# The down products of the first feed-forward: experts weighed per token by VectorE while they are added to the residual

**Profiler page.** How to read it: one execution, slowest core, us unless ns; L and a number is a source line. 1 busy time by engine, 2 the same in 40 slices (tenths; PEclk the granted TensorE clock), 3 DMA queues, 4 the chain that set the end, 5 groups by cost and what they waited for, 6 DMA issues and landing times.

```text
span 411.7 us, 6399 instructions
## 1 busy us (share of the span) xinstructions
PE 366.4 (89%) x2297; PEld 194.5 (47%) x2298; DVE 268.3 (65%) x562; ACT 233.4 (57%) x682; POOL 69.8 (17%) x118
## 2 busy tenths in 40 slices
PE   3797998998997999999768989998889999999996
PEld 2345655685664833577443673542222223322644
DVE  3559986746983227746575776598778888762452
ACT  2257688845784275310456856316778787788320
POOL 6023280001100020002127011003310004300020
PEclk9999999999999999999998999999999999999999
DMA  7940000000000000000000001820057000000000
GB/s 195 269 95 2 2 0 2 0 2 2 1 2 0 2 0 0 2 0 2 1 1 2 0 2 45 222 41 2 1 165 144 2 1 3 1 2 0 2 26 25
DMA packets 15422, 13.02 MB, mean 32 GB/s; under 512 B 3520, under 2 KB 13983, under 8 KB 15391
## 3 DMA queue, kind: packets, MB, share of 16 engines
q1 hardware_dynamic: 14830, 11.72, 11.5%
q10 hardware_dynamic: 561, 0.90, 0.8%
HBM read 8.88 MB, written 3.67 MB: 30 GB/s over the span
## 4 chain that ended last, share of the span: by engine, by line
PE 62%; DVE 16%; ACT 13%; DMA 3%; issue 3%; POOL 2%; SPq 1%; ACTq 0%; DVEq 0%
PE pT L370 6%; PE pC L689 6%; PE pS L579 5%; PE pC L421 5%; PE pS L408 4%; ACT PT L1008 4%; ACT PT L888 4%; PE pC L453 4%; PE pS L681 3%; PE pT L752 3%; DVE nm L1130 3%; PE pT L440 2%; PE pC L383 2%; PE pT L521 2%; PE pC L460 2%
## 5 line engine op out<-in xcount | busy, mean ns | idle before, releaser
L1375 DVE TENSOR_REDUCE mx<-pS 128x2 f32<-128x1024 f32 x64 | 75.9, 1218 | 19.4 <-PE pS L681 19.0
L888 ACT ACTIVATE PT<-pS,nm 128x154 f32<-128x154 f32 x136 | 51.7, 423 | 10.2 <-DVE nm L1130 10.2
L1008 ACT ACTIVATE PT<-pT 128x512 f32<-128x512 f32 x82 | 46.6, 611 | 6.6 <-PE pT L752 4.7
L1130 DVE TENSOR_REDUCE nm<-pS 128x4 f32<-128x616 f32 x48 | 37.6, 794 | 10.9 <-PE pS L408 10.9
L408 PE MATMUL pS<-space 64*128 64x154 f32 x384 | 33.9, 298 | 4.9 <-ACT PT L888 3.4
L689 PE MATMUL pC<-PT,space 128*32 128x512 f32 x256 | 34.1, 605 | 2.0 <-ACT PT L1008 1.9
L1480 POOL TENSOR_SCALAR ve<-mv 128x4 f32<-128x4 f32 x10 | 2.3, 230 | 195.6 <-DVE mv L1068 195.6
L408 PEld LDWEIGHTS pS<-space 64*128 64x128 f32 x384 | 27.9, 187 | 9.8 <-ACT PT L888 3.7
L681 PE MATMUL pS<-space 48*128 48x512 bf16 x128 | 29.7, 382 | 1.7 <-DVE mx L1375 0.9
L888 ACT ACTIVATION_READ_ACCUMULATOR PT<-pS,nm 128x1 f32 x136 | 30.7, 225 | 0.0
L1008 ACT ACTIVATE PT<-pC 128x512 f32<-128x512 f32 x46 | 28.1, 610 | 4.6 <-PE pC L752 3.4
(11 more groups left out here) (246 smaller groups left out, 655.0 us busy)
## 6 DMA issues: line engine op xcount, KB each, us to landing
space<-parts_scratch SPq DMA_DIRECT2D x8, 288.0 KB, 6.4
parts_scratch<-space SPq DMA_DIRECT2D x4, 384.0 KB, 2.7
parts_scratch<-space SPq DMA_DIRECT2D x4, 256.0 KB, 3.1
space<-parts_scratch SPq DMA_DIRECT2D x8, 96.0 KB, 2.3
x<-in_x_dram SPq DMA_DIRECT2D x2, 256.0 KB, 4.7
space<-in_L_xattn_Wq_dram SPq DMA_DIRECT2D x1, 512.0 KB, 5.6
space<-in_L_xattn_Wo_dram SPq DMA_DIRECT2D x1, 512.0 KB, 6.1
space<-in_L_ffn_up_w_dram SPq DMA_DIRECT2D x1, 512.0 KB, 6.0
```

The costliest lines, as they stand in the source:

```text
L888: last = A.activation(pq(n, u, q).rearrange("p (i k e) -> p i k e", i=2, e=2)[:, j // 2, :, j % 2], ps[:, c:c + T], ACT.Exp, bias=nm[:, u ...
L1008: A.activation(PT[:, 4 * kt + j, :], ps[:, :], ACT.Exp, scale=SSCALE)\
L1130: V.tensor_reduce(nm[:, u % 2, q, :], ps[:, :].rearrange("p (e k) -> p e k", e=2)[:, :, 0:2 * T].rearrange("p e (i k) -> p i e k", i=2), A ...
L1375: V.tensor_reduce(mx[:, u % 2, k // 2, j:j + 2], ps[:, :].rearrange("p (i k) -> p i k", i=2), AX.X, ALU.max).then_inc(freed(("ss", u, k)), 1)
```

**Old kernel.**

| | us |
|---|---|
| median of 3 runs | 415.2 |
| lowest, highest | 414.68, 415.28 |
| the profiled execution, its own time | 413.46 |
| its span, first to last instruction | 411.7 |
| TensorE busy | 366.4 (89%) |
| VectorE busy | 268.3 (65%) |
| ScalarE busy | 233.4 (57%) |
| GpSimd busy | 69.8 (17%) |
| mean granted clock of TensorE | 0.992 |

**Computes.**

```python
def _L0_ffn_ref(x, gate_w, up_w, up_b, down_w, down_b, sh_up_w, sh_up_b, sh_down_w, sh_down_b):
    xf = x.reshape(-1, d)
    shared = jax.nn.silu(x @ sh_up_w + sh_up_b) @ sh_down_w + sh_down_b
    logits = xf @ gate_w.T
    scores = jax.nn.softmax(logits, axis=-1)
    topk_w, topk_i = jax.lax.top_k(scores, TOP_K)
    topk_w = topk_w / (topk_w.sum(axis=-1, keepdims=True) + 1e-20)
    comb = (jax.nn.one_hot(topk_i, NUM_EXPERTS, dtype=xf.dtype) * topk_w[..., None]).sum(axis=1)
    h = jnp.einsum('nd,edh->neh', xf, up_w) + up_b
    h = jax.nn.silu(h)
    ye = jnp.einsum('neh,ehd->ned', h, down_w) + down_b
    y = jnp.einsum('ned,ne->nd', ye, comb).reshape(b, s, d)
    return y + shared

x = x + _L0_xattn_ref(_layernorm(x), ctx_768, ...)
x = x + _L0_ffn_ref(_layernorm(x), ...)
x = x + _L1_xattn_ref(_layernorm(x), ctx_768, ...)
x = x + _L1_ffn_ref(_layernorm(x), ...)
```

**Change tried.** The shares are no longer broadcast. TensorE multiplies the unweighed hidden values of each expert with its down weights into half of a buffer of ring S (`expert`, two experts to a buffer). There the tokens are on the partitions, and VectorE forms x = product * share + x with one `scalar_tensor_tensor` for each token tile, the share being a scalar per partition: four for each expert, 64 in all. The weighed down bias and the shared expert (`shared_down`, 16 matmuls in ring C) are copied to SBUF by ScalarE, and GpSimd adds them to x (`add_shared`) before VectorE's first sum of the row. The order around this stage changes as well: the shares' transposes of row 0 stand between the eighth and ninth up product of row 1; the statistics of row 1 stand ahead of the first maximum of the next stage, and two maxima are taken in a row; ScalarE runs one exponential on a small tile whose result nobody reads, after its last copy of the stage; in the second layer's unit 0 the values stand ahead of xT and the queries of unit 2.

```diff
@@ -204,6 +204,8 @@
         m.used = xa[0].words - B * wide_v
         VS = [m.take(wide_v) for _ in range(B)]
         VS = [v.rearrange("p (q h d) -> p q h d", q=QT, h=HS) for v in VS]
+        shared_out = spare[:, 0:B * S].rearrange("p (b s) -> p b s", b=B)
+        unread = sb("unread", [P, 1])
         m = Room(spare)
         OS = m.take(2 * S).rearrange("p (i s) -> p i s", i=2)
         On = m.take(QT * HS * DS).rearrange("p (q h d) -> p q h d", q=QT, h=HS)
...
@@ -493,10 +499,13 @@
                     turn(u)
                     scores(a, u + 1, 2)
                     scores(a, u + 1, 3)
+                    if (n, u) == (1, 0):
+                        values(u)
                     if u + 2 < len(uu) and uu[u + 2][1] == 0:
                         xt(2 * n, uu[u + 2][0])
                     queries(a, u + 2)
-                    values(u)
+                    if (n, u) != (1, 0):
+                        values(u)
                 if n == 0:
                     keysT(xa[1])
                     project(a, len(uu) - 1)
@@ -526,58 +535,64 @@
                         last = mm(ps[:, S * i:S * (i + 1)], w, xT[:, b, :], start=True, stop=True)
                 last.then_inc(full(("up", n, b, e)), 1)
 
+            def share_rows(b):
+                pe.wait_ge(comb_ready, b + 1)
+                ps = claim("C", ("combT", b))
+                for q in range(QT):
+                    last = tr(ps[0:E, q * P:(q + 1) * P], comb[:, b, q, :], ident[:, :])
+                last.then_inc(full(("combT", b)), 1)
+
+            def shared_down(b):
+                ps = claim("C", ("sh", b))
+                pe.wait_ge(W["dnw"], 48)
+                taken(pe, ("combT", b))
+                for q in range(QT):
+                    mm(ps[:, q * D:(q + 1) * D], combT[:, b, q * P:(q + 1) * P], dnb[:, :], start=(q == 0),
+                       stop=False, skip_group_check=True)
+                taken(pe, ("up", 0, b, E))
+                for q in range(QT):
+                    last = mm(ps[:, q * D:(q + 1) * D], hidden(0, b)[:, E, q * P:(q + 1) * P], dnw[:, E, :],
+                              start=False, stop=True, skip_group_check=True)
+                last.then_inc(full(("sh", b)), 1)
+
+            def expert(b, e):
+                if e % 2 == 0:
+                    claim("S", ("de", b, e // 2))
+                    taken(pe, ("up", 0, b, e + 1))
+                ps = BANK[at[("de", b, e // 2)][0]]
+                for q in range(QT):
+                    c0 = S * (e % 2) + q * D
+                    last = mm(ps[:, c0:c0 + D], hidden(0, b)[:, e, q * P:(q + 1) * P], dnw[:, e, :],
+                              start=True, stop=True)
+                last.then_inc(full(("de", b, e // 2)) if e % 2 else halved, 1)
+
...
@@ -590,26 +605,22 @@
                             context_values(xa[1], r, (0, 2))
                     for e in range(E + 1):
                         up(0, b, e)
-                weight_rows(0, 0)
-                weights(0, 0, 0)
-                weights(0, 0, 1)
-                for b in range(B):
-                    downs(0, b, -2)
-                    downs(0, b, -1)
-                    for e in range(E):
-                        downs(0, b, e)
-                        if b == 0 and e == 3:
-                            weight_rows(0, 1)
-                        if e + 2 < E:
-                            weights(0, b, e + 2)
-                        elif b == 0:
-                            weights(0, 1, e + 2 - E)
-                        if b == 1 and e == 4:
-                            xt(2, 0)
-                        if b == 1 and e == 5:
-                            queries(xa[1], 0)
                         if b == 1 and e == 7:
-                            scores(xa[1], 0, 0)
+                            share_rows(0)
+                shared_down(0)
+                for e in range(E):
+                    expert(0, e)
+                    if e == 3:
+                        share_rows(1)
+                    if e == 5:
+                        shared_down(1)
+                for e in range(E):
+                    expert(1, e)
+                    if e == 3:
+                        xt(2, 0)
+                    if e == 5:
+                        queries(xa[1], 0)
+                scores(xa[1], 0, 0)
 
             def ffn1_first(u, kt):
                 u -= len(units[2]) - 3
@@ -908,12 +919,15 @@
                     exponentials(u + 1, 2, 3)
                     if ahead == u + 1:
                         xt(3, 0)
-                    queries(a, u + 2)
+                    if (n, u) != (1, 0):
+                        queries(a, u + 2)
                     exponentials(u + 1, 3, 4)
                     if ahead == u + 1:
                         self_in(0)
                     outputs(u, 0)
                     outputs(u, 1)
+                    if (n, u) == (1, 0):
+                        queries(a, u + 2)
                 if n == 0:
                     keysT(xa[1])
 
@@ -930,12 +944,17 @@
                     A.activation(hidden(n, b)[:, 2 * e:2 * e + 2, :].rearrange("p e s -> p (e s)"), ps[:, :],
                                  ACT.Relu).then_inc(freed(("up", n, b, e)), 1)
 
+            def share_rows(b):
+                ps = filled(act, ("combT", b))
+                cp(combT[:, b, :], ps[0:E, :]).then_inc(freed(("combT", b)), 1)
+
+            def shared_down(b):
+                ps = filled(act, ("sh", b))
+                cp(shared_out[:, b, :], ps[:, :]).then_inc(freed(("sh", b)), 1)
+
             def weight_rows(n, b):
                 ps = filled(act, ("cT", n, b))
                 cp(cT[:, b, :], ps[0:3 * E, 0:256].bitcast(BF16)).then_inc(freed(("cT", n, b)), 1)
-                if n == 0:
-                    ps = filled(act, ("combT", b))
-                    cp(combT[:, b, :], ps[0:E, :]).then_inc(freed(("combT", b)), 1)
 
             def ffn0():
                 for b in range(B):
@@ -945,8 +964,12 @@
                         gate(0, 1)
                     for e in range(E + 1):
                         up(0, b, e)
-                weight_rows(0, 0)
-                weight_rows(0, 1)
+                        if b == 1 and e == 7:
+                            share_rows(0)
+                shared_down(0)
+                share_rows(1)
+                shared_down(1)
+                A.activation(unread[:, :], mhalf[:, 0:1], ACT.Exp)
                 queries(xa[1], 0)
 
             def ffn1_first(u, kt):
@@ -1171,7 +1194,7 @@
                     divide(0, 2)
                     divide(0, 3)
                 else:
-                    maxima(a, 0, 1, 3)
+                    maxima(a, 0, 2, 3)
                     divide(0, 0)
                     queries(a, 1)
                     maxima(a, 0, 3, 4)
@@ -1247,15 +1270,7 @@
                 seq(V.tensor_reduce(g1[:, b, :, 2], c, AX.X, ALU.add))
                 seq(V.tensor_scalar(g1[:, b, :, 2], g1[:, b, :, 2], 1e-20, None, ALU.add))
                 seq(V.reciprocal(g1[:, b, :, 3], g1[:, b, :, 2]))
-                ins = tt(c, c, g1[:, b, :, 3:4].broadcast_to(wide), ALU.mult)
-                seq(ins)
-
-                p1, p2, p3 = (cparts[:, b, :, k, :] for k in range(3))
-                r = cr[:, b, :, :]
-                seq(V.tensor_copy(p1, c))
-                seq(tt(r, c, p1, ALU.subtract))
-                seq(V.tensor_copy(p2, r))
-                tt(p3, r, p2, ALU.subtract).then_inc(cparts_ready, 1)
+                tt(c, c, g1[:, b, :, 3:4].broadcast_to(wide), ALU.mult).then_inc(comb_ready, 1)
 
             def logits1(b):
                 ps = filled(dve, ("gate", 1, b))
@@ -1300,12 +1315,32 @@
             def weights(n, b, e):
                 ps = filled(dve, ("cb", n, b, e))
                 if e == 0:
-                    ups = E + 1 if n == 0 else 2
-                    taken(dve, ("up", n, b, ups - 1))
-                    taken(dve, ("up", n, b, ups - 2))
-                h = hidden(n, b)[:, e, :] if n == 0 else \
-                    hidden(n, b)[:, 2 * e:2 * e + 2, :].rearrange("p e s -> p (e s)")
+                    taken(dve, ("up", n, b, 1))
+                    taken(dve, ("up", n, b, 0))
+                h = hidden(n, b)[:, 2 * e:2 * e + 2, :].rearrange("p e s -> p (e s)")
                 tt(h, h, ps[:, :], ALU.mult).then_inc(freed(("cb", n, b, e)), 1)
+
+            def expert(b, e):
+                pair, first = 4 * b + e // 2, e % 2 == 0
+                if e == 0:
+                    dve.wait_ge(xs_ready, b + 1)
+                    dve.wait_ge(comb_ready, b + 1)
+                if first:
+                    dve.wait_ge(halved, pair + 1)
+                    ps = BANK[at[("de", b, e // 2)][0]]
+                else:
+                    ps = filled(dve, ("de", b, e // 2))
+                for q in range(QT):
+                    c0 = S * (e % 2) + q * D
+                    if e and first and q == QT - 1:
+                        taken(dve, ("de", b, e // 2 - 1))
```

(42 more changed lines are left out.)

51 lines of the change are left out of this document (16 added, 35 removed).

**Outcome.** The edit saved 0.72% of the run time.

| | before | after |
|---|---|---|
| median | 414.95 us (6 runs, the three told above among them) | 412.1 us (6 runs, 411.76 to 412.85 and one of 421.51) |
| ratio after / before, with 95% interval | | 0.9928 [0.99, 0.9956] |
| the profiled execution, its own time | 413.46 us | 412.85 us |
| its span | 411.7 us | 411.0 us |
| TensorE busy | 366.4 us | 362.5 us |

The kernel is 0.7% faster, about 3 us. The run of 421.51 is in a slower state (mean granted clock 0.951, against 0.975 to 0.983 in the other five) and is left out of the ratio. The time lies in the 8-in-10 range of the prediction and 2.3 us above its point, and the gain is a little over half of the 5.4 us forecast.

What follows compares the result with a forecast made beforehand. TensorE was taken to set the pace of the down phase. An earlier first exponential takes 5.4 us off the profiled 413.46, giving 408.1; plus 1.7 to the median, 409.8 us, own range 408.6 to 411.0, 8-in-10 407.2 to 413.0.

Steps and rivals of the forecast that it cites:

- 8-in-10 range: Whole kernel's time, 407.2 to 413.0 us, covering the low-clock and table-load rivals but not the two of slower sums.
- 5.4 us forecast: Second layer's first exponential at 196.65 us against 202.04, a gain carried unchanged to the end.
- distance of the sums: VectorE's 64 weighed sums stand 0.26 us apart, 1.04 us an expert, bounded by 0.194 and 0.38.
- (a): VectorE's sums do not overlap and stand 0.38 us apart: 5.4 us lost, time 415.2; chance 0.07.
- (b): VectorE's sums need two cycles an element without overlap, 0.51 us apart: time 423.5; chance 0.05.
- (e): ScalarE's dummy exponential does not keep the table and the load comes back: time 411.1; chance 0.03.
- (c): TensorE has a further low-clock stretch, in the expert phase or over queries 2: 1.5 us, time 411.3; chance 0.23.
- the forecast's own range: Whole kernel's time, 408.6 to 411.0 us around 409.8, given a chance of 0.50.
- the expert phase is otherwise full: Argument against a further low-clock stretch: TensorE's only idle time among the experts is 184.3 to 186.3 us.
- at the same price: Start of the second layer: the first low-clock stretch returns with queries 1 in it, costing as before (3.31 us queries).
- (d): The first low-clock stretch misses queries 1, 3.31 us becoming 1.98: 1.3 gained, time 408.5; chance 0.12.
- The fill: Second layer's reordered unit 0: TensorE's saving returned by VectorE's divisions, 0.2 us left, bound 0.5, counted as nothing.

Runs made afterwards that it cites:

- kernels with fillers: Changed kernel with TensorE's idle gaps filled by matmuls nobody reads: ratio to the kernel before 0.9849 filling expert phase and fill, 0.9835 expert phase only.
- old fill order: Changed kernel with the second layer's unit 0 back in its order of before, xT and queries 2 ahead of values: 412.53 us, ratio 0.9911.
- no dummy: Changed kernel without ScalarE's exponential on the unread tile: 413.31 us, ratio 0.9936 to the kernel before.
- before + dummy: Kernel before with only the unread exponential added after ScalarE's last copies of the first feed-forward: 412.51 us, ratio 0.9923.

**Why the prediction was right, and where it fell short.**

**The stage, up to the first clock drop: right to a tenth.** The forecast's times are on the time scale of the kernel before, so 2.10 is taken off those of the changed one; the two rows at the full clock are from the kernels with fillers.

| step | forecast | measured |
|---|---|---|
| ninth up product ends | 168.2 | 168.0 |
| first weighed sum | 172.3 | 172.31 |
| distance of the sums | 0.26 (0.194 to 0.38) | 0.259 |
| VectorE's wait at the seventh expert of row 0 | 1.1 | 1.07 |
| row 0 summed | 181.75 | 181.84 |
| its statistics end | 183.1 | 183.16 |
| wait at the seventh expert of row 1, full clock | 1.2 | 1.01 |
| first exponential, full clock | 196.65 | 196.24 |

The distance came from two other instructions with a scalar per partition, and they were the right neighbours. Rivals (a) and (b) fell with it. For (a), the prediction took a rule from the Trainium skill ("VectorE: DVE Perf Modes", "The DRAIN you can't avoid") and put the sums 0.38 apart by it. It left out the end of that paragraph, by which a next operation that is not held starts earlier. The sums here are 0.343 us long and 0.259 apart, which decides against the rule as the prediction told it and agrees with that end. The dummy exponential kept its table, worth 1.28 as forecast, so (e) fell too.

**The clock: wrong, and rival (c) is what happened.** 412.1 us lies outside the forecast's own range of 408.6 to 411.0, and inside the wide one because that made room for (c). The forecast had one low stretch at the old price and the queries of unit 2 at the full clock. The second half was right (1.98). But "the expert phase is otherwise full" did not hold TensorE's clock over its own gap: idle for 2.17 us ahead of 188.4, it fell to 1.2 GHz at 189.4. Rival (c) had 0.23 and 411.3 us for this; its price of 1.5 for the place was good, as the first exponential lost 55.11 - 53.47 = 1.64. What (c) did not have is that the first stretch grew as well: from the first exponential to the first turn it took 11.31 us, against 10.39 before; with the clock held it takes 8.74, and 8.93 in the kernel before. Before, one stretch of three microseconds covered the queries of unit 1; after, one of seven and one of three covered the scores, the same queries (3.70 instead of 3.31) and the first turn's transposes. The sentence that carried this over "at the same price" is the term that was mis-sized, by 0.92 in this execution; in the two that lack the second of these stretches (old fill order, no dummy) the time was 10.87 and 10.52, 0.5 and 0.1 above before. Rival (d), queries 1 at the full clock, was seen only in the profiled execution of before + dummy.

**Where 5.4 went.** With the clock held the stage gives 5.80 at the first exponential. Less 1.64 for the low stretch among the experts and 0.92 for the longer one in the fill, plus 0.28 from turn to turn, less 0.27 until norm 0 (the new order's price there, at either clock), less 0.48 until norm 1 (0.42 of it the scratch transfer, 2.94 instead of 2.52) and 0.03 to the end: 2.74, beside 3.0 at the medians. The profiled executions differ by only 0.6, since after had the stretch at 39 us and before had none there. Of the 14 profiled executions nine show such a stretch at 36 to 43 us, whatever their kernel; it is worth about 1.2 us. Three of the nine had another at 70 to 74 us, worth 1.65 more. No single profile should be read for a total.

**The fill: right for the wrong comparison.** I priced the reorder at nothing, turn to turn 228.1 - 212.43 = 15.7, and it was 15.57 (15.82 with the clock held). But the 15.85 before was an order with its queries at the low clock. With fillers the old order takes 14.21 to 14.22, in both designs. I noted the low clock over these queries and took it as part of the order's price, where it was a separate cost that six fillers remove. So the sum was right for the change as made, and misleads on the reorder, which loses 1.6 us to the second turn at the full clock.

**What stays open.** What makes the scratch round trip 2.5 or 4.2 us; and which of the two groups of fillers of the expert phase keeps the fill at the full clock; why the dummy exponential gained more in the kernel before, at the median, than its table load. The median of the changed kernel is 2.3 above my point; 1.64 + 0.92 of clock would be enough for that, but how often an execution has each stretch can't be read from one profile per kernel.

**What to carry to other kernels.**

When a change takes work off the engine that sets the pace, ask for each new idle stretch of TensorE what follows it: here 2.2 us of idleness cost 1.6 us, and eight useless matmuls (1.9 us) in the gap won them back; in one execution a gap shorter by 0.5 us did so without them. Compare two orders only with the clock held in both, since an order can look equal because the other one runs at 1.2 GHz. And take the cheap part of a change first: one dummy activation in the kernel before gave a ratio that can't be told from that of the whole rewrite (0.9923 and 0.9928, each within about 0.4%).

**What the runs showed of the hardware.**

- A sum with a scalar per partition, product in PSUM and residual in SBUF, 128x128 float32, is 0.343 us long; back to back 0.259 apart over 24 of them.
- A gap of 2.17 us in TensorE's work, with float32 work that kept it busy on both sides, was followed by a stretch at 1.2 GHz in all three executions that had it (189.4 to 192.8 us in the changed kernel); a gap of 1.67 at the same place, in one execution, was not. At 36 to 43 us, in code that no run changes, a low stretch came in nine executions of fourteen.
- The table load ahead of the first exponential cost its 1.28 us in full although ScalarE had stood idle for 6.01 us before it: it was issued only with that exponential. An unread exponential drew it forward into idle time (181.49), where it cost nothing, and the copies between the two (189.07, 193.37) brought no further load.
- The same transfer of partial products to the scratch took between 2.52 and 4.23 us, and one issue on SyncE's queue 0.42 or 1.14 to 1.54 us.
